# Dense attention of a graph network: outputs of a block beside its own probabilities, with a quarter of the next block's scores ahead of them

### What does this kernel compute?

```python
h = jnp.maximum(_layernorm(x, axis=-1), 0.0)
q = h @ Wq.T + bq
k = key @ Wk.T + bk
v = value @ Wv.T + bv
scores = jnp.einsum('nd,md->nm', q, k) / scale
adj_scores = scores * adj_matrix
adj_scores = jnp.where(jnp.abs(adj_scores) < 1e-05, -1000000000.0, adj_scores)
prob = jax.nn.softmax(adj_scores, axis=-1)
x = x + jnp.einsum('nm,md->nd', prob, v) @ Wm.T + bm
...
# a second graph layer with 8 heads and a small MLP follows
```

### Which lines change?

TensorE's order becomes: a quarter (four pairs, one ring) of the scores of block b+1, the outputs of block b, the other three quarters of the scores of block b+1. The sums of the probabilities' mass over the partitions move from ahead of the outputs to behind them, and VectorE waits for them in `finish`. `h_t` gets a second buffer with a semaphore of its own; block 1's is loaded at the start, and each later one when the scores two blocks before it are done. VectorE finishes block b-1, not b-2, inside the masking of block b, and GpSimd moves its rows in the same order. The last block's outputs use the output banks, not the score banks.

```diff
--- before.py
+++ after.py
@@ -423,7 +423,7 @@
 
         strip = sb("strip", [P, 2 * JP, QB])
         prob = sb("prob", [P, 2, 2 * JP, QB], F16)
-        h_t = sb("h_t", [P, 2, T, QB], F16)
+        h_t = [sb("h_t", [P, 2, T, QB], F16)]
         adj = sb("adj", [P, 2, 2, QB])
         least = sb("least", [P, 2, QB])
         weight = sb("weight", [P, 2, QB])
@@ -434,7 +434,9 @@
         ones = sb("ones", [P, 1])
         mass = sb("mass", [P, 2, QB])
         total, inv = sb("total", [P, 2]), sb("inv", [P, 2])
-        h_in, res_in, ones_in, stored, narrowed = (sem(n) for n in ("h_in", "res_in", "ones_in", "stored1", "narrowed"))
+        h_t.append(sb("h_t_odd", [P, 2, T, QB], F16))
+        h_in = [sem(f"h_in{par}") for par in range(2)]
+        res_in, ones_in, stored, narrowed = (sem(n) for n in ("res_in", "ones_in", "stored1", "narrowed"))
         adj_in = [sem(f"adj_in{i}") for i in range(2)]
         scored, score_free = sem("scored"), sem("score_free")
         abs_done, mark_done, pair_done, least_done, least_clear, bound_in = (sem(n) for n in ("abs_s", "mark_s", "pair_s", "least_s", "least_clear", "bound_in"))
@@ -465,36 +467,43 @@
                         load_adj(b, kk * 2 + par, par)
 
 
-            sp.dma_start(h_t[:].rearrange("p a t i -> p (a t i)"), ht_dram[0]).then_inc(h_in, 16)
+            sp.dma_start(h_t[0][:].rearrange("p a t i -> p (a t i)"), ht_dram[0]).then_inc(h_in[0], 16)
+            sp.dma_start(h_t[1][:].rearrange("p a t i -> p (a t i)"), ht_dram[1]).then_inc(h_in[1], 16)
             load_block(0)
-            with sp.Fori(1, BLOCKS) as b:
-
-                sp.wait_ge(scored, b * JP)
-                sp.dma_start(h_t[:].rearrange("p a t i -> p (a t i)"), ht_dram[b]).then_inc(h_in, 16)
-                load_block(b)
+            with sp.Fori(0, (BLOCKS - 2) // 2) as bb:
+                for par in range(2):
+                    b = bb * 2 + (1 + par)
+                    sp.wait_ge(scored, b * JP)
+                    sp.dma_start(h_t[par][:].rearrange("p a t i -> p (a t i)"), ht_dram[bb * 2 + (2 + par)]).then_inc(h_in[par], 16)
+                    load_block(b)
+            load_block(BLOCKS - 1)
 
         @block.tensor
         def _(pe):
-            def scores(b):
-                wait_alone(pe, h_in, b * 16 + 16, sems.pe)
-                with pe.Fori(0, JP // RING) as kk:
-                    for j, bank in enumerate(SCORE_BANKS):
-                        pe.wait_ge(score_free, (b * JP + kk * RING + j) + 1)
-                        for a in range(2):
-                            jt = (kk * RING + j) * 2 + a
-                            first = True
-                            for t in range(T):
-                                key = [g[:, hl, t, bass.ds(jt * P, P)] for hl in range(2)]
-                                for kh, hh in ((0, 0), (0, 1), (1, 0)):
-                                    last = nc.tensor.matmul(psum[:, bank, a * QB:(a + 1) * QB], key[kh], h_t[:, hh, t, :],
-                                                            start=first, stop=(t == T - 1 and kh == 1))
-                                    first = False
-                        last.then_inc(scored, 1)
+            def score_round(b, par, kk):
+                for j, bank in enumerate(SCORE_BANKS):
+                    pe.wait_ge(score_free, (b * JP + kk * RING + j) + 1)
+                    for a in range(2):
+                        jt = (kk * RING + j) * 2 + a
+                        first = True
+                        for t in range(T):
+                            key = [g[:, hl, t, bass.ds(jt * P, P)] for hl in range(2)]
+                            for kh, hh in ((0, 0), (0, 1), (1, 0)):
+                                last = nc.tensor.matmul(psum[:, bank, a * QB:(a + 1) * QB], key[kh], h_t[par][:, hh, t, :],
+                                                        start=first, stop=(t == T - 1 and kh == 1))
+                                first = False
+                    last.then_inc(scored, 1)
+
+            def first_scores(b, par, visit):
+                wait_alone(pe, h_in[par], visit * 16 + 16, sems.pe)
+                score_round(b, par, 0)
+
+            def other_scores(b, par):
+                with pe.Fori(1, JP // RING) as kk:
+                    score_round(b, par, kk)
 
             def outputs(b, banks=OUTPUT_BANKS):
-                if banks is OUTPUT_BANKS:
-
-                    pe.wait_ge(res_done, 1 + b * 2)
+                pe.wait_ge(res_done, 1 + b * 2)
 
                 def key_tile(jt, start, stop):
                     for s in range(2):
@@ -506,12 +515,6 @@
                         last = nc.tensor.matmul(out, low, v[:, 0, jt, :], start=False, stop=stop)
                     return last
 
-                pe.wait_ge(mass_done, 1 + (b + 1) * JP)
-                for s in range(2):
-                    for a in range(2):
-                        last = nc.tensor.matmul(psum[:, banks[2 + s], 0:1], mass[:, a, s * P:(s + 1) * P], ones[:],
-                                                start=(a == 0), stop=(a == 1))
-                last.then_inc(mass_summed, 1)
                 pe.wait_ge(low_done, 1 + b * JP + 1)
                 key_tile(0, True, False)
                 key_tile(1, False, False).then_inc(prob_used, 1)
@@ -522,15 +525,26 @@
                 pe.wait_ge(low_done, 1 + b * JP + JP)
                 key_tile(2 * JP - 2, False, False)
                 key_tile(2 * JP - 1, False, True).then_inc(prob_used, 1)
+                pe.wait_ge(mass_done, 1 + (b + 1) * JP)
+                for s in range(2):
+                    for a in range(2):
+                        last = nc.tensor.matmul(psum[:, banks[2 + s], 0:1], mass[:, a, s * P:(s + 1) * P], ones[:],
+                                                start=(a == 0), stop=(a == 1))
+                last.then_inc(mass_summed, 1)
 
             pe.wait_ge(ones_in, 1)
-            scores(0)
-            with pe.Fori(1, BLOCKS) as b:
-                scores(b)
-                outputs(b - 1)
-
-            pe.wait_ge(score_free, RING + BLOCKS * JP)
-            outputs(BLOCKS - 1, SCORE_BANKS)
+            first_scores(0, 0, 0)
+            other_scores(0, 0)
+            with pe.Fori(0, (BLOCKS - 2) // 2) as bb:
+                for par in range(2):
+                    b = bb * 2 + par
+                    first_scores(b + 1, 1 - par, bb + par)
+                    outputs(b)
+                    other_scores(b + 1, 1 - par)
+            first_scores(BLOCKS - 1, 1, BLOCKS // 2 - 1)
+            outputs(BLOCKS - 2)
+            other_scores(BLOCKS - 1, 1)
+            outputs(BLOCKS - 1)
 
         @block.vector
         def _(dve):
@@ -635,6 +649,7 @@
 
                 if s == 0:
                     dve.wait_ge(prob_used, b * JP + JP)
+                    wait_alone(dve, mass_summed, b + 1, sems.dve)
                     for i in range(2):
                         ins = nc.vector.tensor_copy(total[:, i:i + 1], psum[:, banks[2 + i], 0:1])
                     ins.then_inc(total_done, 1)
@@ -659,16 +674,13 @@
             FIRST = 0
             mask_scores(0, None)
             probabilities(FIRST)
-            mask_scores(1, None)
-            probabilities(1)
-            with dve.Fori(2, BLOCKS) as b:
-                mask_scores(b, b - 2)
+            with dve.Fori(1, BLOCKS) as b:
+                mask_scores(b, b - 1)
                 probabilities(b)
-            for b, banks in ((BLOCKS - 2, OUTPUT_BANKS), (BLOCKS - 1, SCORE_BANKS)):
-                for s in range(2):
-                    finish(b, s, banks)
-                    row_statistics(b, s)
-                row_variances(b)
+            for s in range(2):
+                finish(BLOCKS - 1, s)
+                row_statistics(BLOCKS - 1, s)
+            row_variances(BLOCKS - 1)
 
         @block.scalar
         def _(act):
@@ -730,14 +742,11 @@
 
             narrow_edges(0)
             top_of(0)
-            narrow_edges(1)
-            top_of(1)
-            for b in range(2, BLOCKS):
-                move_rows(b - 2)
+            for b in range(1, BLOCKS):
+                move_rows(b - 1)
                 narrow_edges(b)
                 top_of(b)
-            for b in (BLOCKS - 2, BLOCKS - 1):
-                move_rows(b)
+            move_rows(BLOCKS - 1)
             pool.wait_ge(narrowed, 2 * BLOCKS * 16)
```

### What does the profiler show before the change?

The page is one execution under the profiler, slowest core; times in us unless marked ns, Lnnn a source line. Parts: engine busy times, 40 slices in busy tenths (PEclk is TensorE's granted clock), DMA queues, the critical chain, the costliest instruction groups (busy, mean ns, idle before and its releaser), DMA issues. The chain is left out here.

```text
span 3221.0 us, 89256 instructions
## 1 busy us (share of the span) xinstructions
PE 3051.8 (95%) x29188; PEld 2391.1 (74%) x29188; DVE 2454.1 (76%) x4448; ACT 2074.6 (64%) x3270; POOL 267.3 (8%) x350
## 2 busy tenths in 40 slices
PE   7998599999999999999995989999999999999989
PEld 4445466666666666666643779999999999999944
DVE  3665788888888888888833788888888888888765
ACT  1454444544454444444414589999999999999665
POOL 0221000000000000000005340000000000000000
PEclk8999799999999999999997999999999999999989
DMA  4444313333333333333304241112115111112134
GB/s 146 154 155 111 68 62 77 79 81 81 78 85 85 85 85 85 85 85 85 72 16 127 69 127 51 54 54 64 47 51 186 51 48 47 53 55 62 46 139 155
DMA packets 205715, 269.01 MB, mean 84 GB/s; under 512 B 12192, under 2 KB 152736, under 8 KB 203232
## 3 DMA queue, kind: packets, MB, share of 16 engines
q1 hardware_dynamic: 195808, 224.37, 21.6%
q0 software_dynamic: 9728, 41.95, 7.4%
HBM read 271.20 MB, written 62.19 MB: 104 GB/s over the span
## 5 line engine op out<-in xcount | busy, mean ns | idle before, releaser
L1512 PE MATMUL psum<-x_parts,upper 128*128 128x195 bf16 x8192 | 1167.6, 248 | 14.5 <-DVE upper L1400 14.5
L1512 PE MATMUL psum<-x_parts,lower 128*128 128x130 f16 x8192 | 1167.2, 221 | 0.0
L1354 ACT ACTIVATE gate<-s_row,gate_d 128x512 int8<-128x512 f32 x1792 | 1100.0, 709 | 45.3 <-DMA s_row<-srow_dram 33.4
L1512 PEld LDWEIGHTS psum<-x_parts,upper 128*128 128x128 fp8e4 x8192 | 798.3, 97 | 16.3 <-issue 12.7
L1512 PEld LDWEIGHTS psum<-x_parts,lower 128*128 128x128 fp8e4 x8192 | 800.8, 98 | 0.1
L489 PE MATMUL psum<-h_t,g 128*128 128x256 f16 x6144 | 680.0, 274 | 47.9 <-DVE strip L551 34.9
L489 PEld LDWEIGHTS psum<-h_t,g 128*128 x6144 | 604.0, 98 | 124.5 <-issue 48.7
L504 PE MATMUL psum<-v,prob 128*128 (+1 forms) x1024 | 389.3, 380 | 0.0
L506 PE MATMUL psum<-v,prob 128*128 (+1 forms) x1024 | 389.2, 380 | 0.0
L505 PE MATMUL psum<-v,prob 128*128 (+1 forms) x1024 | 389.2, 380 | 0.0
L682 ACT ACTIVATE weight<-strip 128x512 f32 x256 | 161.3, 630 | 345.3 <-DVE strip L551 344.5
(11 more groups left out here) (183 smaller groups left out, 2896.2 us busy)
## 6 DMA issues: line engine op xcount, KB each, us to landing
adj<-adjT SPq DMA_DIRECT2D x256, 256.0 KB, 2.6
edges<-edge_dram SPq DMA_DIRECT2D x64, 512.0 KB, 3.9
edge_dram<-adjT POOLq DMA_DIRECT2D x32, 512.0 KB, 11.5
s_row<-srow_dram SPq DMA_DIRECT2D x64, 256.0 KB, 3.4
key_t<-keyT SPq DMA_DIRECT2D x8, 1024.0 KB, 5.5
x_tile<-x SPq DMA_DIRECT2D x32, 256.0 KB, 3.1
value_t<-valueT SPq DMA_DIRECT2D x8, 1024.0 KB, 5.3
ht_dram<-h_stage SPq DMA_DIRECT2D x16, 512.0 KB, 2.9
```

The lines of the kernel that those rows point to most:

```text
L1354: ins = nc.scalar.activation(gate[:, c % RING, a], s_row[:, h % 2], ACT.Sign, scale=1.0, bias=node["gate_d"][:, t:t + 1, gr * GROUP + h])
L1512: return nc.tensor.matmul(psum[:, h % 2 * SUBS + s, cols], stationary, x[:, h, tile].rearrange("p q c -> p (q c)"), start=start, stop=stop ...
```

### How long did it take before?

| what | value |
|---|---|
| time, median of 3 | 3223.95 us (3220.3 to 3225.12) |
| the profiled execution | 3223.02 us, span 3221.0 us |
| TensorE busy | 3051.8 us (95%) |
| VectorE busy | 2454.1 us (76%) |
| ScalarE busy | 2074.6 us (64%) |
| GpSimd busy | 267.3 us (8%) |
| VectorE shift of a pair (L606), low half (L610) | 684 ns, 692 ns each |
| VectorE product of a tile (L551) | 478 ns each, two for a pair |
| TensorE output matmul (L504 to L506) | 380 ns each, started 215 ns apart at the full clock |

### Faster or slower?

The kernel now needs 0.97% less time.

The changed kernel takes 3191.05 us (median of 4 runs, 3188.27 to 3194.09), the kernel before in the same runs 3224.53 us (3220.3 to 3227.78). The ratio is 0.9903, with a 95% interval of 0.9887 to 0.992; the medians lie 33 us apart. The profiled execution has a span of 3187.8 us where that of before had 3221.0 us.

What follows compares the result with a forecast made beforehand. TensorE was taken to set the pace in the dense attention, idle only where the two-stage order fills and drains. About 46 us removed and about 20 us added: 3223.95 - 46 + 20 = 3198 us, range 3187 to 3217 us.

Steps and rivals of the forecast that it cites:

- The cover: Steady blocks: the 9.9 us from last score to first low half fits under 10.5 us of next scores.
- outputs would not starve once begun: Dense attention: VectorE's work on a pair, about 2.1 us, is shorter than TensorE's 2.6 us on that pair's outputs.
- The spare time: Steady blocks: 0.6 us left over when a quarter of the next scores covers the wait for the first low half.
- waits removed: stop, h_t in front of block 1, end: TensorE's waits that go: 34.9 us stop in block 1, 4.0 us for h_t before it, 2.9 us at the drain.
- slow clock removed: Slow TensorE clock that goes: about 2.4 us after the long stop and 2 us assumed at the drain.
- added: wait of block 0's outputs: Block 0: 14.6 us to its first low half, of which 4.1 us are bare.
- added: wait of block 15's outputs: Last block: no next scores to cover the chain, so its 9.9 us are bare.
- added: slow clock behind the two: Two slow-clock restarts of TensorE, about 5 us together.
- added: mass sums behind the last outputs: End of dense attention: the mass sums now come behind the last outputs and add 1 us.
- The way to the other side: Chain or VectorE backlog grows 3 us: 15 blocks each lose some 2.4 us, more with clock dips; about 3236 us; slower 0.11.
- the 4.0 us wait for h_t in front of block 1: In front of block 1: 4.0 us of the 13.0 us waited for h_t, counted as removed; the other 9.0 us remain.

### Why was the prediction right, and which of its terms were off?

**The main cause.** The medians lie 33 us apart, and 29.4 us of it are shown to come from the change. TensorE bounds the dense attention. The old order ran the outputs one block behind the scores, and so made TensorE stand still once for a whole set of probabilities: 34.9 us in block 1, with 4.0 us for the load of h_t ahead of it and 2.9 us at the end. The new order has waits of 4.2 us (block 0) and 10.1 us (block 15) instead. In a kernel of the old order whose block 0 alone took the new one, so that the lag began at block 2, the stop moved there (29.9 us) and the time stayed (ratio 0.9998): the stop is the price of the lag. The steady blocks take 84.17 us in both kernels, so what the dense attention gained lies at its two ends.

**The cover holds, and it is what makes the new order free.** In the new order the outputs of a block need its own probabilities. The prediction said that the chain from a block's last score to its first low half (masking, minimum, GpSimd's reduction, exponential of the first pair), 9.9 us, fits under the 10.5 us that a quarter of the next block's scores gives TensorE to do. The chain measured 9.96 us, and the outputs started without idle time. The forecast that outputs would not starve once begun held too: TensorE has no further wait in any block. With the quarter put behind the outputs, every block waited 10 us or more and the kernel took 3365.0 us; with half of the quarter ahead, 4.85 us a block and 3298.6 us; with the whole quarter but a chain 1.3 us longer, 0.85 us a block and 3209.5 us. The spare time was given as 0.6 us; from the landed low half to the first output it is 0.37 us.

**The terms of the sum**, from the traces of the two kernels. "Slow clock" is the time that TensorE loses at half its clock after it has stood still:

| term | forecast, us | measured, us |
|---|---|---|
| waits removed: stop, h_t in front of block 1, end | 41.8 | 41.8 |
| slow clock removed | 4.4 | 7.5 |
| added: wait of block 0's outputs | 4.1 | 4.2 |
| added: wait of block 15's outputs | 9.9 | 10.1 |
| added: slow clock behind the two | 5 | 4.6 |
| added: mass sums behind the last outputs | 1 | 1.3 |

The measured terms leave 29.1 us, the forecast ones 26. The slow clock removed is made up of three parts. Behind the 4.0 us wait, 96 score matmuls took 12.32 us instead of 10.64 (1.7). Behind the stop, 288 took 33.97 us instead of 31.60 (2.4). At the end the outputs took 44.23 us instead of 41.60 and the mass sums 1.74 us instead of 0.95 (3.4). The prediction left out the first part and put 2 us for the last: this term was mis-sized by 3 us.

Slow here is the lower of the two levels, 1.2 instead of 2.4 GHz. Windows of the kernel before, on both sides of the end of the stop at 383.9 us (PEclk, the granted clock as a share of the full one, is the third number from the end):

```profile
370.00:384.00 14.00, 0.09 (x1) 0.10 (x2) 11.21 (x20) 5.69 (x10) 0.00 (x0) 0.50 0.00 0
384.00:390.00 6.00, 6.00 (x35) 4.47 (x36) 4.95 (x11) 4.03 (x6) 0.00 (x0) 0.60 0.44 128
390.00:400.00 10.00, 10.00 (x94) 8.96 (x92) 9.65 (x19) 6.71 (x10) 0.00 (x0) 1.00 0.37 111
```

The granted clock was 0.50 while TensorE stood still, 0.60 in its first 6 us of work and 1.00 in the 10 us behind them. The Trainium skill puts it so (TensorE: Matmul & The Clock Gate, Part 1): "the default state is throttled, and activity releases the throttle". This trace agrees.

**What the change is not shown to have caused.** From the first score to the first matmul of the next stage the two traces differ by 29.4 us (1430.0 and 1400.7). Some 4.5 us of the difference of the spans lie behind that point, in stages that no edit touched. That stretch took between 1494.1 and 1502.9 us in the traces of the eight kernels, with the kernel before at the upper end, and 24 runs of the kernel before reached from 3215 to 3227 us. So this part is no more than such scatter, but with one trace for each kernel it is not shown what it is. It makes up most of what the change brought beyond the forecast, together with the 3 us of slow clock: the miss of 7 us, 3191 instead of 3198, is only in part a term of the sum.

**The second h_t buffer is worth nothing by itself and much with the new order.** The prediction listed the 4.0 us wait for h_t in front of block 1 as removed beside the stop. The sum was right, since both go. But the wait alone was worth nothing: the old order with two buffers took as long as before (ratio 0.9998), and the stop grew from 34.9 to 40.9 us. In the new order the buffer is worth about 216 us: with a single one the kernel took 3407.0 us. The load of 512 KB took 13 to 14 us in the steady blocks and not the 3.2 us seen in front of block 1. In every slow case it was issued 0.7 to 1.4 us behind two copies on GpSimd's queue, which narrow the adjacency. The old order hid this under 42 us of outputs; with the quarter of scores next in line nothing would. The prediction did not look at this landing time. That its forecast held all the same is luck in this point: the change brought the buffer along.

**The way to the other side was a real one.** The prediction's main worry was a chain 3 us longer, which it put at 3236 us. The run with a chain 1.3 us longer shows the slope without a fall of the clock: each steady block came 1.0 us later. With waits near 5 us each block also paid 2.4 us of slow clock. For waits of 2.4 us in 15 blocks, 3236 us leaves only 2 us for the clock in all; the one wait of such a length in the traces, 2.85 us at the end of the old order, was followed by a loss of 3.4 us. So that figure was probably too low; no run had waits of this length in every block.

### What carries over to other kernels?

A lag of one block between two stages costs its filling once, however many blocks follow. It can be had back where the chain between the stages (here 10 us) is shorter than the work that may run ahead of it (here one ring of four PSUM banks, 10.5 us). Read both times from the trace before, since what is not covered is paid in every block and not once: a wait of 4.85 us became 7.3 us with the slow clock. Before an operand's load loses the work that hides it, look at its landing time in the steady blocks, not in the first one.

### What did the runs show of the hardware that was not expected?

- The same load of 512 KB landed in 3.2 us alone or issued 0.35 us ahead of two software-queue copies that narrow float32 to one byte (512 KB written by each), and in 13 to 14 us when issued 0.7 to 1.4 us behind them.
- The loss to the slow clock does not grow with the wait: it was 2.4 us on average behind waits of 4.9 us and 2.0 us behind waits of 10 us. It differed from 1.3 to 2.9 us between blocks with equal waits, in a pattern that came back: with waits of 10 us the outputs took 44.5, 43.7, 43.2, 43.0 and 42.9 us in blocks 1 to 5, and nearly the same in blocks 6 to 10 and 11 to 15 but for the last. Fourteen waits of 0.8 to 1.2 us left the granted clock at 1.00, while one of 2.85 us was followed by 0.50.
